# Wider score matmuls in a first attention, and the states of a selective scan summed on TensorE

**Trace summary.** One profiled execution on the slowest core, in us unless ns is written; L12 is line 12 of the kernel. 1 busy time (PEld: TensorE's weight loads), 2 busy tenths in 40 slices (PEclk: granted clock), 3 DMA queues, 4 the chain that ended last, 5 costly groups with the idle time before them and its releaser, 6 DMA issues. The chain is left out here.

```text
span 3326.9 us, 63636 instructions
## 1 busy us (share of the span) xinstructions
PE 2613.7 (79%) x22422; PEld 1565.6 (47%) x22422; DVE 2124.3 (64%) x3639; ACT 1490.7 (45%) x2334; POOL 1019.5 (31%) x1347
## 2 busy tenths in 40 slices
PE   3799999999985778775857967964888888876667
PEld 1466666666663564553324734732333333334545
DVE  4476777777777756755978638646666555545454
ACT  2355555555553444433215425421444444443443
POOL 2233333333324414311967017011222222221111
PEclk7598999999997889887988978976888777778898
DMA  7344444444421101100002002014111111100000
GB/s 184 92 111 102 102 114 114 109 115 113 109 71 48 32 15 40 27 14 3 0 29 50 6 24 50 7 40 153 40 38 39 38 38 40 42 12 12 8 12 20
DMA packets 222883, 184.23 MB, mean 55 GB/s; under 512 B 39748, under 2 KB 191896, under 8 KB 220696
## 3 DMA queue, kind: packets, MB, share of 16 engines
q1 hardware_dynamic: 222744, 182.35, 21.5%
HBM read 103.02 MB, written 60.25 MB: 49 GB/s over the span
## 5 line engine op out<-in xcount | busy, mean ns | idle before, releaser
L2238 ACT ACTIVATE dh_probT<-dh_tt 128x1024 f32<-128x1024 f32 x288 | 291.8, 1028 | 370.7 <-PE dh_tt L2010 370.7
L739 DVE TENSOR_REDUCE ah_negmax<-ah_scores 128x1 f32<-128x1024 f32 x256 | 313.5, 1225 | 8.9
L762 ACT ACTIVATE ah_probT<-ah_turned 128x512 f32<-128x512 f32 x256 | 152.9, 597 | 358.5 <-PE ah_turned L636 358.5
L808 POOL TENSOR_TENSOR ah_far<-ah_masks,ah_raw 128x512 f32<-128x512 f32 x128 | 134.3, 1049 | 577.7 <-ACT ah_raw L768 577.3
L2171 DVE TENSOR_REDUCE dh_tile_max<-dh_sa 128x8 f32<-128x1024 f32 x192 | 234.7, 1222 | 108.4 <-PE dh_sa L1975 108.0
L636 PE MATMUL ah_turned<-ident_s,ah_prob 128*128 128x128 f32 x2048 | 287.0, 285 | 1.4 <-ACT ah_prob L783 1.4
L783 ACT ACTIVATE ah_prob<-ah_scores,ah_negmax 128x1024 f32<-128x1024 f32 x256 | 284.0, 1109 | 0.0
L736 DVE TENSOR_TENSOR ah_scores<-ah_scores,ah_cwin 128x256 f32<-128x256 f32 (+1 forms) x256 | 106.6, 416 | 260.4 <-PE ah_scores L622 138.8
L636 PEld LDWEIGHTS ah_turned<-ident_s,ah_prob 128*128 128x128 f32 x2048 | 246.0, 153 | 2.3 <-issue 2.2
L2039 PE MATMUL dh_outp<-dh_probT,dh_v 128*32 128x512 f32 (+3 forms) x1536 | 232.7, 650 | 2.6 <-ACT dh_outT L2243 2.3
L724 DVE COPY ah_probT<-ah_turned 128x512 f32<-128x512 f32 x256 | 176.8, 691 | 22.8 <-PE ah_turned L636 20.7
(11 more groups left out here) (481 smaller groups left out, 5926.4 us busy)
## 6 DMA issues: line engine op xcount, KB each, us to landing
aa_win<-ah_band SPq DMA_DIRECT2D x128, 256.0 KB, 3.9
ah_pwin<-aa_win SPq DMA_DIRECT2D x128, 192.0 KB, 3.4
ah_cwin<-aa_win SPq DMA_DIRECT2D x128, 192.0 KB, 3.8
ffn0a_v_prev<-ffn0a_v_own SPq DMA_DIRECT2D x14, 520.0 KB, 4.5
ffn1a_v_prev<-ffn1a_v_own SPq DMA_DIRECT2D x14, 520.0 KB, 4.8
dh_q_s<-df_qh SPq DMA_DIRECT2D x64, 96.0 KB
dh_k_s<-df_kh SPq DMA_DIRECT2D x64, 96.0 KB
dh_q_t<-df_qh SPq DMA_DIRECT2D x64, 96.0 KB, 2.4
```

The lines of the kernel that those rows point to most:

```text
L739: dve.tensor_reduce(negmax[:, s % 2:s % 2 + 1], row, AX.X, ALU.max, negate=True).then_inc(max_ready, 1)
L762: act.activation(probT[:, s % 2, 0:QT // 2, :], turned[:, 0:QT // 2, :], ACT.Copy).then_inc(kept_a, 1)
L2238: act.activation(probT[:, j], tt[:, (TS * par + j) % 2], ACT.Exp).then_inc(exp_done, 1)
```

**Timings so far.**

| | us |
|---|---|
| median of 3 runs (lowest, highest) | 3340.72 (3325.8, 3362.01) |
| the profiled execution: its own time, its span | 3328.67, 3326.9 |
| busy in the whole span: PE, DVE, ACT, POOL | 2613.7, 2124.3, 1490.7, 1019.5 |
| first attention, 800 us of it (160 to 960): PE, PEld, DVE, ACT, POOL | 757.55, 515.77, 587.59, 465.22, 266.58 |
| the same: granted TensorE clock, DMA share | 0.98, 0.46 |
| row maxima (one for each query tile) from 200 to 900 | 205 |
| selective scan, 40 us of it (1600 to 1640): PE, DVE, ACT, POOL | 32.20, 40.00, 10.35, 37.40 |
| the same: granted TensorE clock | 1.00 |

**Computes.**

```python
# first attention: 16 heads of 8
q, k, v = (split_heads(hidden_states @ W + b) ...)
scores = jnp.einsum('bhqd,bhkd->bhqk', q, k) / scale
pos_k = (rel_embeddings @ Wk + bk) ...            # 64 positions
c2p = jnp.take_along_axis(einsum('bhqd,hpd->bhqp', q, pos_k), clip(rel + 32), axis=-1)
p2c = jnp.take_along_axis(einsum('bhkd,hpd->bhkp', k, pos_k), clip(-rel + 32), axis=-1)
scores = scores + (c2p + p2c transposed) / scale
probs = jax.nn.softmax(scores, axis=-1)
ctx = jnp.einsum('bhqk,bhkd->bhqd', probs, v)
# selective scan: 16 states
z = jax.nn.sigmoid(x @ Wz + bz); x_ssm = x @ Wx + bx
Bm = x @ WB + bB; C = x @ WC + bC
dt = jax.nn.softplus(x @ Wdt + bdt); A = -jnp.exp(A_log)
h = exp(dt[..., None] * A) * h_before + x_ssm[..., None] * (dt[..., None] * Bm[..., None, :])
y = jnp.einsum('bdn,bn->bd', h, C)
out = (y * z) @ Wout + bout
```

**Modification.** First attention. The operands of the scores have 66 rows in place of 57: the 9 far rows of the queries lie twice, once filled only in the first half of each tile, once only in the second half. The 64 keys at the diagonal come from a buffer `kx_s` of their own, so that one matmul of 64 columns does for all 128 queries what two matmuls of 64 x 64 did. The transposes of the window are all issued after the matmuls of both banks. The band products read own buffers (`qb_s`, `kb_s`, `tb_s`) of 66 rows, of which 18 are cleared once, loaded two heads ahead. GpSimd clears four operand buffers before the first loads.

Selective scan. B is projected once, in the stage before, copied three times on 96 rows, biased, and split into three bf16 parts; C is projected once as tokens x 16. A state's B is spread over the partitions by a bf16 matmul with a 0/1 matrix. After the scan TensorE turns h in eight 128 x 128 blocks, ScalarE copies each block with the token's C as its scale, and TensorE adds the 16 states in PSUM by f32 matmuls with the identity. VectorE multiplies y with the gate once for each batch. GpSimd adds nothing any more.

The diff, cut to its core (of the scan stage mostly the new lines; the old ones stand above):

```diff
-KROWS = STACK + FARROWS
+KROWS = STACK + 2 * FARROWS
...
-        tb_s = st.sb("tb", [STACK, 2, 2 * (P + 1)], BF16)
+        kx_s = st.sb("kx", [KROWS, 2, QT, 64], BF16)
+        qb_s = st.sb("qb", [KROWS, 2, SEQ], BF16)
+        kb_s = st.sb("kb", [KROWS, 2, SEQ], BF16)
+        tb_s = st.sb("tb", [KROWS, 2, 2 * (P + 1)], BF16)
...
+                def load_band(g, par):
+                    for dst, src in ((qb_s, qh[g]), (kb_s, kh[g]), (tb_s, tab[g])):
+                        sp.dma_start(dst[0:STACK, par, :], src).then_inc(band_ops[par], 16)
...
                 def load_head(g, par):
-                    for dst, src in ((q_s[0:STACK, par, :], qh[g]), (kp_s[0:STACK, par, :], kh[g]), (tb_s[:, par, :], tab[g])):
-                        sp.dma_start(dst, src).then_inc(band_ops[par], 16)
-                    for dst, src in ((q_s[STACK:KROWS, par, :], qf[g]), (kp_s[STACK:KROWS, par, :], kf[0, g]), (km_s[0:STACK, par, :], kh[g]),
-                                     (km_s[STACK:KROWS, par, :], kf[1, g])):
...
+                    upper, lower = slice(STACK, STACK + FARROWS), slice(STACK + FARROWS, KROWS)
+                    halves = lambda a: a.rearrange("r (t h c) -> r t h c", t=QT, h=2)
+                    q_far, q_rows = halves(qf[g]), q_s[:, par, :]
+                    for dst, src in ((q_s[0:STACK, par, :], qh[g]), (kp_s[0:STACK, par, :], kh[g]),
+                                     (halves(q_rows[upper])[:, :, 0, :], q_far[:, :, 0, :]),
+                                     (halves(q_rows[lower])[:, :, 1, :], q_far[:, :, 1, :]),
+                                     (kp_s[upper, par, :], kf[0, g]), (kp_s[lower, par, :], kf[0, g]),
+                                     (km_s[0:STACK, par, :], kh[g]), (km_s[upper, par, :], kf[1, g]),
+                                     (km_s[lower, par, :], kf[1, g]),
+                                     (kx_s[0:STACK, par], halves(kh[g])[:, :, 0, :]),
+                                     (kx_s[upper, par], halves(kf[1, g])[:, :, 0, :]),
+                                     (kx_s[lower, par], halves(kf[0, g])[:, :, 0, :])):
                         sp.dma_start(dst, src).then_inc(base_ops[par], 16)
...
                         g1 = 2 * i + par + 1
+                        if not last:
+                            load_band(g1 + 1, par)
                         since(sp, window_added, QT * (g1 - 1))
                         load_head(g1, 1 - par)
...
+                sp.wait_ge(ops_clear, 4)
+                load_band(0, 0)
+                load_band(1, 1)
                 load_head(0, 0)
                 window_trip(0, 0)
...
-                        pe.matmul(shared[:, k, 0:P + 1], q_s[0:STACK, par, ts], tb_s[:, par, 0:P + 1], start=True,
+                        pe.matmul(shared[:, k, 0:P + 1], qb_s[:, par, ts], tb_s[:, par, 0:P + 1], start=True,
                                   stop=True)
-                        mm = pe.matmul(shared[:, k, P + 1:BW], kp_s[0:STACK, par, ts], tb_s[:, par, P + 1:BW],
+                        mm = pe.matmul(shared[:, k, P + 1:BW], kb_s[:, par, ts], tb_s[:, par, P + 1:BW],
                                        start=True, stop=True)
...
+                    cuts = ((0, lo, kp_s[:, par, :]), (lo, lo + 64, None), (lo + 64, SEQ, km_s[:, par, :]))
+                    turns = [kt for kt in (t - 1, t, t + 1) if 0 <= kt < QT]
                     for bank in range(2):
                         b0, b1 = bank * 512, (bank + 1) * 512
...
+                        todo = [(max(c0, b0), min(c1, b1), k) for c0, c1, k in cuts if max(c0, b0) < min(c1, b1)]
+                        closed = not any(b0 <= kt * P < b1 for kt in turns)
+                        for j, (c0, c1, k) in enumerate(todo):
+                            rhs = kx_s[:, par, t, :] if k is None else k[:, c0:c1]
+                            mm = pe.matmul(scores[:, s % 2, bank, c0 - b0:c1 - b0], q_s[:, par, lo:lo + P], rhs, start=j == 0,
+                                           stop=closed and j == len(todo) - 1, skip_group_check=True)
+                    for j, kt in enumerate(turns):
+                        bank, at = kt * P // 512, kt * P % 512
+                        last = j == len(turns) - 1 or turns[j + 1] * P // 512 != bank
+                        mm = pe.matmul(scores[:, s % 2, bank, at:at + P],
+                                       pwin[:, par, kt, (t - kt + 1) * P:(t - kt + 2) * P], ident[:], start=False,
+                                       stop=last, is_transpose=True, skip_group_check=True)
                     mm.then_inc(base_done, 1)
...
+                pool.memset(q_s[:], 0.0).then_inc(ops_clear, 1)
+                pool.memset(qb_s[:], 0.0).then_inc(ops_clear, 1)
+                pool.memset(kb_s[:], 0.0).then_inc(ops_clear, 1)
+                pool.memset(tb_s[:], 0.0).then_inc(ops_clear, 1)
...
+                pe.wait_ge(b_loaded, 64)
+                for c in range(NCH):
+                    if c >= 2:
+                        pe.wait_ge(b_kept, c - 1)
+                    pe.matmul(banks[0:BROWS, 6 + c % 2, :], wb[:], xT[:, c * 512:(c + 1) * 512], start=True,
+                              stop=True).then_inc(b_mm, 1)
+                pe.wait_ge(gate, NCH - 1)
+                for t in range(NT):
+                    mm = pe.matmul(banks[:, 0, t * NSTATE:(t + 1) * NSTATE], xT[:, t * P:(t + 1) * P], wc[:], start=True, stop=True)
+                mm.then_inc(c_mm, 1)
...
+                for c in range(NCH):
+                    dve.wait_ge(b_mm, c + 1)
+                    dve.tensor_scalar(b_val[:, c * 512:(c + 1) * 512], banks[0:BROWS, 6 + c % 2, :], bb[:, 0:1], None,
+                                      ALU.add).then_inc(b_kept, 1)
+                dve.wait_ge(c_mm, 1)
...
+                dve.tensor_tensor(ct[:], banks[:, 0, 0:NT * NSTATE].rearrange("p (t n) -> p t n", n=NSTATE), bias,
+                                  ALU.add).then_inc(c_kept, 1)
...
+                dve.tensor_copy(bparts[:], b_val[:]).then_inc(b_split, 1)
                 dve.wait_ge(decayed, 1)
                 dve.tensor_scalar(dt[:], dt[:], 1.0, None, ALU.add).then_inc(plus_one, 1)
+                dve.wait_ge(b_split, 1)
+                dve.tensor_tensor(b_rest[:], b_val[:], bparts[:], ALU.subtract).then_inc(b_split, 1)
+                dve.wait_ge(b_split, 2)
+                dve.tensor_copy(bparts[NROW:2 * NROW], b_rest[NROW:2 * NROW]).then_inc(b_split, 1)
+                dve.tensor_copy(bparts[2 * NROW:BROWS], b_rest[2 * NROW:BROWS]).then_inc(b_split, 1)
+                dve.wait_ge(b_split, 4)
+                dve.tensor_tensor(bparts[2 * NROW:BROWS], b_rest[2 * NROW:BROWS], bparts[2 * NROW:BROWS],
+                                  ALU.subtract).then_inc(b_split, 1)
                 dve.wait_ge(logged, 1)
                 dve.tensor_tensor(dt[:], dt[:], pos[:], ALU.add).then_inc(dt_ready, 1)
                 dve.wait_ge(dt_ready, 1)
...
+def attn_b_scan(nc, d, cst, banks, z, dt, dtx, bparts, ct, y):
...
+        row_one = st.sb("row_one", [BROWS, NSTATE])
+        pick = st.sb("pick", [BROWS, NSTATE, D], BF16)
...
+        hcT = st.sb("hcT", [P, 2, QT, D])
...
             @block.tensor
...
+                def spread(k):
+                    since(pe, inp_ready, k - 1)
...
+                        mm = pe.matmul(banks[:, 2 * (k % 2) + c, :], pick[:, k % NSTATE, :], bparts[:, tok:tok + 512],
...
+                    mm.then_inc(b_done, 1)
...
+                def turn(k):
+                    pe.wait_ge(scanned, k + 1)
+                    for half in range(2):
+                        since(pe, weighed, 2 * (k - 1) + half + 1)
+                        for j in range(HALF):
+                            t = half * HALF + j
+                            mm = pe.transpose(banks[:, 4 + half, j * P:(j + 1) * P], h[:, k % 2, t * P:(t + 1) * P], ident[:])
+                        mm.then_inc(turned, 1)
...
+                def add_up(k):
+                    n = k % NSTATE
+                    if n == 0 and k:
+                        pe.wait_ge(y_kept, k // NSTATE)
+                    for half in range(2):
+                        pe.wait_ge(weighed, 2 * k + half + 1)
+                        for j in range(HALF):
+                            t = half * HALF + j
+                            mm = pe.matmul(banks[:, 6 + half, j * P:(j + 1) * P], hcT[:, k % 2, t, :], ident[:],
+                                           start=n == 0 and j == 0, stop=n == NSTATE - 1 and j == HALF - 1,
+                                           skip_group_check=True)
+                    mm.then_inc(y_added, 1)
...
+                spread(0)
...
+                    if k + 1 < N:
+                        spread(k + 1)
+                    if k >= 1:
+                        add_up(k - 1)
+                    turn(k)
+                add_up(N - 1)
...
             @block.scalar
...
+                def decays(k):
+                    since(act, scanned, k - 1)
...
+                def weigh(k):
```

(117 more changed lines are left out.)

31 lines of the change are left out of this document (1 added, 30 removed).

**Outcome.** Change in run time: -3.4%.

The changed kernel took 3223.39 us (median; 3216.29 to 3226.36) against 3333.26 us before (3315.83 to 3362.01). The ratio is 0.9659, 95% interval 0.9586 to 0.9732: 110 us less. The forecast was 3270 us, with a range down to 3232; the measured time lies 9 us under it.

The account below looks back on a forecast made before the run. In the first attention TensorE looked like the bound, with a ScalarE ring as tight; GpSimd's addition held the scan. Terms -62 + 7 - 25 + 5 = -75 us, of which 70 taken: 3270 us, range 3232 to 3312.

Parts of the forecast that it names:

- A ring through ScalarE binds: copy, exponential, turn.: First attention: ScalarE's copy, next exponential and TensorE's turn release the next copy; 2.88 us a tile, about 3.45 with a band.
- A head takes 27.3 us now, so 2.0 less each, 62 us in all.: First attention: each of 32 heads falls from 27.3 us nearly to the floor of about 25.3, 62 us less.
- The wait for the table, 18.6 us, is gained.: First attention: TensorE's wait for the table, 18.6 us on 25 heads, goes; gained in band tiles, where TensorE comes late.
- The clears cost 7 us at the start.: Before the first loads: three clears of operands and one of the tables add 7 us.
- A state of the scan falls from 4.57 to about 3.8 us, the parts of B cost 5: 20 us less.: Selective scan: new ring of ScalarE, TensorE and hand-overs saves 25 us over 32 states; preparing B's parts adds about 5 on VectorE.
- The way to the other side, about 3375 us.: Scan state 5.5 us (30 us more), attention tiles held by ScalarE, clears and parts cost 12; chance of slower 0.05.

**Why the prediction was wrong.**

**The main cause of the 110 us.** The attention loop gave 94.6 us of the 104.6 by which the spans of the two profiles differ, in two parts that were measured apart. Loading the band operands (queries, keys and table for the band products) two heads ahead into their own buffers, put into the kernel before alone, made the loop 52 us shorter (891.8 to 839.8; against 906.3, which another profile with the same old attention shows, it would be 66). The 66-row score matmuls gave the other 44 (putting the old ones back into the changed kernel made its loop 841.1 in place of 797.2). The two are no plain sum: with the 66-row matmuls but the loads one head ahead the loop took 919.9 us and the whole kernel 3346 us, no better than before.

| attention loop, us | band operands one head ahead | two heads ahead |
|---|---|---|
| old score matmuls | 891.8 (before); 906.3 (with the new scan) | 839.8 (alone); 841.1 (with the rest of the change) |
| 66-row score matmuls | 919.9 | 797.2 (after) |

**Why the loads count so much.** In the old scheme the next head's operands are loaded after the last tile of the head before the running one has its window added, and the first tile of the running head already asks for them. In the kernel with the wide matmuls and late loads the trace shows what held them: in each of 24 heads from 200 to 900 us the queue was still issuing the window transfers of the head about to run when that last tile had its window. In one of them the tile had it at 507.38 us, the queue came free at 509.23, issued the first load at 509.92 and the table's at 510.93, and the band products could start at 514.27. The products in turn feed the next window transfers, behind which the next loads stand in the queue (538.58 us). This is a second ring, through the one queue, of 28.7 us a head, and it is as long as a head of that kernel's loop (919.9 / 32). The added loads of far rows stand in it too, but the queue still waited for the band in 39 of 49 pairs of window stores, so they seldom held it; no run left them out. The kernel before was slower on TensorE and the same load came 0.9 us after the window was added (median) in place of 2.2: TensorE stood idle 30.2 us for the table, against 66.8 with the wide matmuls (both from 80 to 1000 us). That the tile's pace is what moved this is read from the traces and was not tested apart. Loads two heads ahead are issued a head before they are needed, and no wait for the table is left.

Such a pause costs twice: after an idle wait of 2.2 us the granted clock fell to 0.50, 1.2 GHz, and the same eight turns took 1.95 us for 1.09. With this wait filled by useless matmuls the clock stayed at 1.00 from 200 to 900 us and the loop went from 919.9 to 879.2 us: of the 123 us that the late loads cost, 41 came back with the clock and 82 did not.

**Step by step.**

- *A ring through ScalarE binds: copy, exponential, turn.* Right. Forecast were 2.88 us a tile, 3.45 with a band; measured after were 2.87 and 3.36, 24.9 us a head (797.2 / 32) against a floor of 25.3. With the same matmuls on fewer rows TensorE was busy 30 us more in 700 and the loop only 8 us longer: that is slack.
- *A head takes 27.3 us now, so 2.0 less each, 62 us in all.* This step failed; it is the term that carries the miss: the loop became 94.6 us shorter. The prediction has no term for TensorE's clock. Its 27.3 came from 200 to 900 us and left out the start, where the clock stood at 0.50 until about 151 us though TensorE was busy 5.00 of 5 us. From 350 to 950 us, at full clock, a tile took 3.36 us before (218.4 us of row maxima at 1.225 each), so the whole loop would have taken 858 us at that pace (an estimate), 61 more than the 797.2 after, which hold a start of their own. That is the 62 of the forecast, in part by luck: a head measured 26.9 and 24.9 us where 27.3 and 25.3 were used. The other 34 of the 892 us lie in the slow start and in a stretch at half clock from 312 to 339 us. The kernel after has only a slow start, to 111 us. How much of the 34 is the old form's and how much chance stays open: a second profile with the same old attention was at full clock from 125 us, had six slow stretches later, and its loop took 906.3 us.
- *The wait for the table, 18.6 us, is gained.* This is the same miss seen from its cause: the wait was priced as idle time only. The timeline of the kernel before shows the other half, a turn ahead of such a wait, the wait, and a turn behind it; the turns stay slow until 339 us (1.71 us for the one at 338.12):

```profile
309.22 1.07 PE L636 MATMUL ah_turned<-ident_s,ah_prob 128*128 128x128 f32 x8
311.51 0.23 PE L596 MATMUL ah_shared<-ah_tb,ah_q 48*128 48x129 bf16 x1 [1.22 <-DMA ah_tb<-aa_tab]
...
315.01 1.95 PE L636 MATMUL ah_turned<-ident_s,ah_prob 128*128 128x128 f32 x8
```

  With the loads two heads ahead and nothing else changed, the wait and the slow stretches in the loop were gone and the loop was 52 us shorter.
- *The clears cost 7 us at the start.* Measured 5.3.
- *A state of the scan falls from 4.57 to about 3.8 us, the parts of B cost 5: 20 us less.* Right, a little high: a state takes 3.92 us, the scan with the stages about it is 16.0 us shorter. The ScalarE pieces took 2.18 us where 1.8 was assumed (two half rows of 0.9), the sums 2.19 as assumed. Put in alone the new scan could not be told from noise in the total, since the old attention's spread is larger than its gain.
- *The way to the other side, about 3375 us.* Its own terms do not add up to that: 30 and 12 us on 3340.7 make 3383. It did not come: the scan's state became shorter, not longer.

The order of the transposes was not tried by itself; the loop of 839.8 us with the loads alone and of 841.1 with all the change but the score matmuls leaves it little room.

**What to carry to other kernels.**

Make a pipeline's tile faster only together with a look at what its loads have in hand: the time from the moment that a load can be issued to its first use shrinks with the tile, and a load that was just hidden turns into a wait on the fast engine. Look also at what stands before the load in its queue, and whether that depends on what the load feeds. When TensorE's wait is short, read on behind it: if the same instruction takes nearly twice as long after the wait, the wait's price is not its length. And count a loop from its first to its last tile; a steady stretch in the middle leaves out what the start costs.

**What the runs showed of the hardware.**

- Idle gaps of TensorE of 0.90 to 2.90 us before a head's band products were followed, at times, by a fall of the granted clock from 1.00 to 0.50. After one of 1.22 us in the kernel before, half clock lasted from 312 to 339 us; after one of 2.23 us in the kernel with 66-row matmuls and late loads it lasted about 7 us. Not each such gap was: in the profile before one head of 25 from 200 to 900 us, in the kernel with the new scan alone six. In four profiles with the loads two heads ahead the clock is 1.00 from 200 to 900 us. The Trainium skill, "TensorE: Matmul & The Clock Gate", section "HAM oscillation — how this bites in real kernels", tells of a matmul loop that waits for a DMA at each step and starts cold each time; the trace with late loads agrees in the main (granted clock 0.91 from 200 to 900 us): 17 of its 24 heads there have a slow stretch behind the wait, not all.
- Being busy did not bring the clock back at once: the kernel before had TensorE busy 5.00 us in each 5 from 110 to 150 us at a clock of 0.50. The same attention with the new scan behind it was at 1.00 from 125 us, so the length of such a stretch varies with nothing changed in the code of the stage; what ends it was not settled.
- Filling a wait with 32 useless matmuls a head made a kernel faster: its ratio to before went from 0.9977 to 0.9918, its attention loop from 919.9 to 879.2 us.
- Small strided loads kept the SP queue longer than large plain ones: two loads of 9 KB in pieces of 128 bytes took 1.94 us to issue, a plain one of 96 KB 0.37.
- Pauses of 0.17 to 0.23 us stand in the kernel before at many changes of array shape: where weights of 57 rows follow the turns of 128 rows, and where those of 64 x 64 follow. With 66 rows, in the kernel after, no such pause stands before the score weights. The Trainium skill, "TensorEngine Tiling (Array Packing)", section "Key Properties", says that a change of tiling mode drains TensorE; the trace agrees in that. The run on 57 and 48 rows, which has the matmuls of the kernel after in the same number and order, puts the price of the rows at 8 us on 797.
